# First repeat of a two-repeat graph layer: one tile in eight gets its rows from one-hot products, and the counting uses one PSUM bank

## The chip, the cores and the metric

The kernel runs on one core of a Trainium2 chip. The metric is the device time of one execution in microseconds, the lower the better. Engines are named as in the profile: PE is TensorE's products and PEld its weight loads, DVE is VectorE, ACT ScalarE, POOL GpSimd and SP SyncE, which only issues DMAs here.

## What is computed

A graph of 12500 nodes with 16 numbers each and 412500 edges (`src`, `dst`, sorted by `dst`). The layer makes of each edge's 13 attributes a 16x16 matrix, multiplies the source node's row with it, averages over the edges of a target node and feeds the mean to a GRU cell. It does this twice with the same matrices; then it adds a two-hop gather over the same edges.

```python
w = relu(edgefeats @ fnet_w1 + fnet_b1) @ fnet_w2 + fnet_b2
W = w.reshape(-1, nc, nc)
for _ in range(NREPEATS):                      # 2
    xj = hx[edge_src]
    m = jnp.einsum('ei,eio->eo', xj, W)
    agg = segment_sum(m, edge_dst) * inv_deg[:, None]
    hx = _gru_cell(agg, hx, ...)
x = _layernorm(x + hx)
msg = jnp.take(x, dst, axis=0); tmp = jnp.take(msg, dst, axis=0)
x = _layernorm(x + segment_sum(tmp, src))
```

## The kernel before

**Tiles.** 128 edges make a tile, eight tiles (`OT`) an octet, 16 octets (`OPB`) a block. There are 403 octets in 26 blocks (`HB`), the last of three octets. A window is eight octets. Each engine runs the same loop over blocks and octets (`block_of`), in the order in which the code is written; semaphores (`hold`) tie the engines together. Nothing else sets the order. `r` is the repeat, 0 or 1. The first two and last two blocks stand written out, those between run in a loop.

**An octet, engine by engine.** GpSimd gathers the source nodes' rows, one indirect DMA per tile, into `xg` (`gather`, L881), a ring of eight octets. VectorE multiplies these rows with the slot one-hots into `xo` (`spread_rows`, L1688: the *spread*), copies the next octet's slots to PSUM (`place_hots`, L1675), and makes one-hots for the counting (`hots`, L1626). TensorE turns the edge attributes (L1005, "the turn") and makes the hidden layer (L1019), both for octets ahead, then the edge sums of this octet (L1035, L1039; they wait for `xo_done` and for the hidden layer of this octet). ScalarE copies the turned attributes and the hidden layer (L1259, L1268), and then the edge sums (L1307, L1308).

**The counting.** The final two-hop sum is prepared as a histogram while the repeats run. In the first repeat each octet also counts an octet of the block before: ScalarE makes eight sign tiles (`sign_octet`, L1248), TensorE multiplies each with a one-hot (`count_octet`, L990, in bank 4 or 5 by turns), VectorE copies out (`counts_out`, L1640 to L1646), SyncE stores. In the second repeat only the first two blocks count. On VectorE `hots` stands ahead of `spread_rows`, and `counts_out` behind `place_hots`.

**Windows.** In octet 1 of each eight TensorE makes the window's sums (L1077, L1081) behind its count, in octet 3 the merge (L1095, L1099); VectorE makes the window's row one-hots (L1745) in octet 0.

**Rows by one-hots, second repeat only.** In blocks 2 to 24 (`B0` to `B1`) the last two tiles (`TP`) of each octet aren't gathered. Two octets make a group: 512 source numbers, spread to all partitions by one DMA (`src_load`). A node number splits in three bits in the middle and the rest. VectorE cuts the bits (`cut_bits`, L1715, L1716) and makes nine one-hots of 13 over the rest (`node_hots`, L1726), ScalarE the other four in two passes each (`act_hots`, L1293, L1298). TensorE multiplies them with the table `xt`, split in three bf16 parts: 39 products of 512 columns a group (`row_sums`, L1056). VectorE masks by the middle bits (`mask_rows`, L1733), TensorE folds (`row_folds`, L1066), ScalarE places the rows in `xg` (`place_rows`, L1279). The table is loaded into `xt_f` at the start of the second repeat and split on VectorE in block 0 (`split_rows`, L1701, L1704).

Of the kernel before, what the change touches and what calls it, by code (L numbers as in the profile page):

```python
# [25 lines left out]
I32 = mybir.dt.int32  # L26
BF16 = mybir.dt.bfloat16
# [3 lines left out]
P = 128  # L31
# [40 lines left out]
TP = 2  # L72
GE = 2 * TP * P
# [10 lines left out]
assert XH * P * XG >= NODES and XH * NC == P and GE <= 512  # L84
# [16 lines left out]
def program(nc, x, src, dst, ef, w1, b1, w2, b2, wih, whh, bih, bhh, out):  # L101
    with ExitStack() as ctx:
# [149 lines left out]
        node_hot = arena[:, 18560:21888].bitcast(BF16).rearrange("p (g e) -> p g e", g=XG)[:, :, 0:GE]  # L252
        src_all = arena[:, 21888:22912].bitcast(I32).rearrange("p (a e) -> p a e", a=2)[:, :, 0:GE]
        low_bits = arena[:, 22912:23424].bitcast(I32)[:, 0:GE]
        mid_bits = arena[:, 23424:24448].bitcast(I32).rearrange("p (a e) -> p a e", a=2)[:, :, 0:GE]
        own_rows = arena[:, 24448:24960][:, 0:GE]
        apart = arena[:, 24960:25472].bitcast(BF16).rearrange("p (a e) -> p a e", a=AH)[:, :, 0:GE]
# [166 lines left out]
        def group_of(r, b, o, ahead):  # L424

            if r == 0 or (isinstance(b, int) and not B0 <= b + (o + ahead) // OPB <= B1):
                return None
            return (b + (o + ahead) // OPB - B0) * BG + (o + ahead) % OPB // 2

        def by_hand(r, b):  # L430

            return OT - TP if r == 1 and not (isinstance(b, int) and not B0 <= b <= B1) else OT

        def rows_in(r, b, o):

            u, few = b * 2 + o // RING + 1, 16 * (OT - TP)
            before = 128 * r * NSLOT[o % RING]
            if r == 0 or (isinstance(b, int) and b < B0):
                return before + 128 * u
            if isinstance(b, int) and b > B1:  # L440
                return before + 128 * 2 * B0 + few * 2 * (B1 - B0 + 1) + 128 * (u - 2 * (B1 + 1))
            return before + 128 * 2 * B0 + few * (u - 2 * B0)
# [8 lines left out]
        def _(sp):  # L451
# [164 lines left out]
            def src_load(b, o, n):  # L616

                first = ((b + (o + 10) // OPB) * OPB + (o + 10) % OPB) * OT + OT - TP
                hold(sp, bits_cut, n + 1)
                sp.dma_start(src_all[:, o // 2 % 2 ^ 1, :].rearrange("p (a e) -> p a e", a=2),  # L620
                             src_spread(first)).then_inc(src_all_in[o // 2 % 2 ^ 1], 16)

            def src_spread(first):

                two = src[bass.ds(first * P, 2 * TE)].rearrange("(a e) -> a e", a=2)[:, 0:TP * P]
                return two.unsqueeze(0).to_broadcast([P, 2, TP * P])

# [15 lines left out]
            for r in range(REPEATS):  # L643
                def block_of(b, par, i):
                    for o in range(octets_in(b)):
                        q = b * OPB + o
                        n = group_of(r, b, o, 10)
                        if n is not None and o % 2 == 0:
                            src_load(b, o, n)
                        if r == 1 and isinstance(b, int) and (b, o) == (HB - 2, 13):  # L650
                            hold(sp, hwin_stored, 16 * (HOCT + 2))
                            hold(sp, rows_placed, NGROUPS + 2)
                            h_rows(0)
# [22 lines left out]
                with sp.If(flag > 0):  # L676
# [4 lines left out]
                    else:  # L681
                        hold(sp, table, 16)
                        hold(sp, xt_zero, 1)
                        full = NODES // P
                        sp.dma_start(xt_f[:, 0:full, :], hx_tab[0:full * P, :].rearrange("(h l) f -> l h f", l=P)
                                     ).then_inc(xt_in, 16)
                        sp.dma_start(xt_f[0:NODES - full * P, full, :], hx_tab[full * P:NODES, :]).then_inc(xt_in, 16)
# [262 lines left out]
        def _(pe):  # L950
# [43 lines left out]
            for r in range(REPEATS):  # L994
# [48 lines left out]
                def row_sums(n, par, part):  # L1043

                    gs = range(HALF) if part == 0 else range(HALF, XG)
                    if n is None:
                        return
                    hold(pe, node_hot_done, DHOT * n + DHOTS[part])
                    hold(pe, act_hot_done, AH * 2 * n + AH * (part + 1))
                    if part == 0:  # L1050
                        hold(pe, rows_placed, n + 1)
                        if isinstance(n, int) and n == 0:
                            hold(pe, xt_split, PARTS)
                    for g in gs:
                        for k in range(PARTS):
                            mm = pe.matmul(bank[2 + par][:, 0:GE], xt[:, k, g, :], node_hot[:, g, :],  # L1056
                                           start=(g == 0 and k == 0), stop=(g == XG - 1 and k == PARTS - 1))
                        mm.then_inc(node_hot_used, 1)

                def row_folds(n, par):  # L1060
# [4 lines left out]
                    for k in range(2 * TP):  # L1065
                        mm = pe.matmul(bank[2 + par][:, NC * k:NC * (k + 1)], own_rows[:, P * k:P * (k + 1)], fold[:, :],  # L1066
                                       start=True, stop=True)
# [34 lines left out]
                def block_of(b, par, i):  # L1102
                    known = isinstance(b, int)
                    for o in range(octets_in(b)):
# [7 lines left out]
                        if o % 2 == 0:  # L1112
# [895 lines left out]
```

## Time and profile before

| | us |
|---|---|
| median of 3 runs (7755.05 to 7759.39) | 7756.27 |
| the profiled execution | 7747.38 |
| its span | 7745.6 |

| stretch of the span | what runs |
|---|---|
| 0 to about 59 | set-up |
| 59 to about 4160 | first repeat's octets |
| about 4160 to 4280 | GRU cell, store and reload of the node table |
| about 4280 to 7540 | second repeat's octets; blocks 0 and 1 count |
| to the end | GRU cell, two-hop sum, norms |

The span runs from the first to the last instruction of the profiled execution. Busy times of the engines overlap. A granted clock of 1 is TensorE's 2.4 GHz, one of 0.5 its 1.2 GHz. "Issue" is idle time in which the engine waited for nothing that the profile shows.

### The profile page before, as it was taken

Reading aid. Unit: us, or ns where it says so; the run is one execution under the profiler, and the core shown is the slowest. Engines: PE = TensorE matmul, PEld = TensorE weight load, DVE = VectorE, ACT = ScalarE, POOL = GpSimd, SP = SyncE. Lnnn points to the kernel's source line nnn. Section 1 sums busy time; section 2 is a strip of 40 time slices with the busy share of each in tenths; the row PEclk is TensorE's granted clock in tenths of the full one; section 3 lists DMA queues with packets and bytes.
Section 4 is the critical chain, followed back from the end, with each engine's and each line's share of the span. In section 5 each row is a group of like instructions: output and inputs, shape, how many; then the busy total and the mean of one; then the engine's idle time right before and its main releaser. Section 6 shows DMA issues by size and latency. Waiting matters only on the chain.

```text
span 7745.6 us, 166222 instructions
## 1 busy us (share of the span) xinstructions
PE 5717.6 (74%) x46247; PEld 3719.4 (48%) x46247; DVE 3740.8 (48%) x10287; ACT 3259.5 (42%) x7565; POOL 5621.4 (73%) x5778
## 2 busy tenths in 40 slices
PE   2566666666666666666665469999999999999975
PEld 1444444444444444444444245555555555555555
DVE  2444444444444444444444435555555555555533
ACT  0455555555555555455553423333333333333321
POOL 5777777777777777777773777777777777777760
PEclk9666565666665666666666668988889888899875
DMA  5222222222222222222221212222222222222221
GB/s 57 32 38 38 38 36 38 38 38 36 38 37 39 36 37 38 37 37 38 37 38 29 45 34 43 44 43 42 45 42 44 43 43 42 43 42 45 42 53 41
DMA packets 1078668, 310.94 MB, mean 40 GB/s; under 512 B 821596, under 2 KB 1076180, under 8 KB 1076689
## 3 DMA queue, kind: packets, MB, share of 16 engines
q1 hardware_dynamic: 893991, 252.31, 16.5%
q0 software_dynamic: 183744, 47.27, 8.5%
q8 instruction: 455, 7.45, 0.4%
q14 instruction: 478, 3.92, 0.2%
HBM read 193.74 MB, written 105.78 MB: 39 GB/s over the span
## 4 chain that ended last, share of the span: by engine, by line
POOL 48%; PE 22%; issue 18%; DVE 6%; DMA 2%; SPq 1%; DVEq 1%; ACT 0%; POOLq 0%; ACTq 0%
POOL xg L881 48%; PE bank L990 5%; PE bank L1056 5%; PE bank L1081 3%; PE bank L1039 2%; DVE arena L1688 2%; DVE hot_phi L1626 2%; PE bank L1095 1%; PE bank L1197 1%; PE bank L1035 1%; DVE fresh L1641 1%; PE bank L1066 1%; DMA xg<-in_x,src_c 1%; DMA arena<-agg 0%; DMA hist<-zeros 0%
## 5 line engine op out<-in xcount | busy, mean ns | idle before, releaser
L881 POOL DMA_INDIRECT xg<-in_x,src_c x3224 | 3085.6, 957 | 1001.3 <-issue 974.0
L881 POOL DMA_INDIRECT xg<-hx_tab,src_c x2488 | 2495.6, 1003 | 830.4 <-issue 752.7
L1056 PE MATMUL bank<-arena 128*128 128x512 bf16 x7176 | 1771.7, 407 | 2.0 <-DVE arena L1726 1.3
L1248 ACT ACTIVATE arena<-steps_no,bias_c 128x401 bf16<-128x401 f32 x3224 | 1716.3, 620 | 16.2 <-DMA hx_tab<-arena 15.7
L1035 PE MATMUL bank<-slot_hot,xg 128*32 128x8 f32 x12896 | 296.4, 196 | 1769.9 <-DVE arena L1688 1769.1
L1035 PEld LDWEIGHTS bank<-slot_hot,xg 128*32 128x32 f32 x12896 | 234.8, 134 | 2141.9 <-issue 2134.4
L990 PE MATMUL bank<-arena,hot_phi 128*125 128x401 bf16 x3224 | 1242.8, 538 | 9.1 <-ACT arena L1248 6.9
L1688 DVE TENSOR_TENSOR arena<-bank,xg 128x1024 f32<-128x1024 f32 x806 | 981.0, 1217 | 536.4 <-DMA xg<-hx_tab,src_c 364.4
L1056 PEld LDWEIGHTS bank<-arena 128*128 128x128 bf16 x7176 | 731.3, 106 | 931.9 <-issue 264.1
L1307 ACT COPY x_sb<-bank 128x16 f32<-128x16 f32 x806 | 136.4, 169 | 2266.8 <-PE bank L1039 2265.2
L1640 DVE TENSOR_TENSOR h_most<-h_most,hwin 125x400 bf16<-125x400 bf16 x403 | 148.7, 369 | 1857.9 <-PE bank L990 1857.9
L990 PEld LDWEIGHTS bank<-arena,hot_phi 128*125 128x125 bf16 x3224 | 651.5, 213 | 534.4 <-issue 334.3
L1039 PE MATMUL bank<-arena,h_sb 128*32 128x128 f32 x12896 | 740.4, 363 | 3.7 <-issue 3.6
L1081 PE MATMUL bank<-w2x,arena 128*128 128x64 f32 x3264 | 728.9, 401 | 0.0
L1081 PEld LDWEIGHTS bank<-w2x,arena 128*128 128x128 f32 x3264 | 718.0, 311 | 0.0
L1726 DVE TENSOR_SCALAR arena<-arena,node_no 128x512 bf16<-128x512 int32 x1656 | 708.4, 491 | 6.5
L1259 ACT COPY eft<-bank 104x128 f32<-104x128 f32 x403 | 106.9, 265 | 1407.6 <-PE bank L1005 1407.1
L1626 DVE TENSOR_SCALAR hot_phi<-cols,phi_c 128x125 bf16<-128x125 f32 x3224 | 668.7, 297 | 26.4 <-issue 26.4
L1293 ACT ACTIVATE arena<-arena,away_no 128x512 bf16<-128x512 int32 x736 | 492.4, 720 | 36.5 <-issue 30.1
L1039 PEld LDWEIGHTS bank<-arena,h_sb 128*32 128x32 f32 x12896 | 457.3, 146 | 9.4 <-issue 5.5
L1298 ACT ACTIVATE arena<-arena 128x512 bf16<-128x512 bf16 x736 | 418.4, 618 | 0.0
L1019 PE MATMUL bank<-w1x,eft 105*128 105x256 f32 x806 | 378.6, 567 | 23.7 <-ACT h_sb L1268 23.3
(201 smaller groups left out, 4375.1 us busy)
## 6 DMA issues: line engine op xcount, KB each, us to landing
xg<-in_x,src_c POOLq DMA_INDIRECT x3224
h_tab<-h_sb SPq DMA_DIRECT2D x403, 128.0 KB
h_sb<-h_tab SPq DMA_DIRECT2D x403, 128.0 KB
arena<-in_src SPq DMA_DIRECT2D x184, 256.0 KB
xg<-hx_tab,src_c POOLq DMA_INDIRECT x2488
hist<-hwin SPq DMA_DIRECT2D x403, 97.7 KB
ef_sb<-in_edge_attr SPq DMA_DIRECT2D x100, 208.0 KB
arena<-hist SPq DMA_DIRECT2D x4, 2539.1 KB
```

Of the source, the lines that this page charges most:

```text
L881: pool.indirect_dma_start(out=xg[:, o % RING, k, 0:NC], out_offset=None, in_=rows_of, in_offset=bass.IndirectOffsetOnAxis(ap=src_c[:, par, ...
L990: mm = pe.matmul(bank[4 + o % 2][0:NP_, 0:NV + 1], hot_phi[:, o % 2, k, 0:NP_], signs[:, o % 2, k, 0:NV + 1], start=(k == 0), stop=(k == O ...
L1035: pe.matmul(bank[o % 2][XW * j:XW * (j + 1), col:col + NS], xg[:, o % RING, k, :], slot_hot[:, par, OT * o + k, :], start=True, stop=True, ...
L1039: mm = pe.matmul(bank[o % 2][HID * j:HID * (j + 1), P * g:P * (g + 1)], h_sb[:, o % HR, k, :], xo[:, o % 2, k, :], start=True, stop=True, ...
L1056: mm = pe.matmul(bank[2 + par][:, 0:GE], xt[:, k, g, :], node_hot[:, g, :], start=(g == 0 and k == 0), stop=(g == XG - 1 and k == PARTS - 1))
L1081: mm = pe.matmul(to[:, :, NC + 1:], sums[:, i::NC], w2x[:, i, :], start=(i == 0), stop=(i == NC - 1))
L1248: act.activation(signs[:, o % 2, k, 0:NV + 1], steps_no[:, :], ACT.Sign, bias=bias_c[:, par, OT * o + k:OT * o + k + 1]).then_inc(act_sign ...
L1293: act.activation(apart[:, k, :], low_bits[:, :], ACT.Abs, bias=away_no[:, g:g + 1]).then_inc(hot_apart, 1)
L1298: act.activation(node_hot[:, g, :], apart[:, k, :], ACT.Relu, bias=1.0, scale=-1.0).then_inc(act_hot_done, 1)
L1626: ins = dve.tensor_scalar(hot_phi[:, o % 2, k, 0:NP_], cols3[:, 0:NP_], phi_c[:, par, OT * o + k:OT * o + k + 1], None, ALU.is_equal)
L1688: dve.tensor_tensor(xo[:, o % 2, :, :].rearrange("p k (n i) -> p k n i", n=NS), hots_at(o).unsqueeze(3).to_broadcast([P, OT, NS, NC]), xg[ ...
L1726: ins = dve.tensor_scalar(node_hot[:, g, :], low_bits[:, :], node_no[:, g:g + 1], None, ALU.is_equal).then_inc(node_hot_done, 1)
```

## The change

The first repeat gets row groups as well, with one tile of eight (`TPS` is 1 in the first repeat and 2 in the second), so 256 numbers a group. All helpers take their place and size from the repeat. In the first repeat the one-hots of two groups share `node_hot` as halves (`hot_cols`), and products, folds and placing use bank 5 (`rows_bank`). The counting has bank 4 alone, and a count waits for the copy-out of the count before. The steps stand elsewhere in the octet than in the second repeat. VectorE's spread now stands ahead of the counting's one-hots in both repeats. The table is loaded from `x` and split in block 1, and again in the second repeat.

```diff
-TP = 2
-GE = 2 * TP * P
+TPS = (1, 2)
+GES = [2 * tp * P for tp in TPS]
...
-            return OT - TP if r == 1 and not (isinstance(b, int) and not B0 <= b <= B1) else OT
+            return OT if isinstance(b, int) and not B0 <= b <= B1 else OT - TPS[r]
...
+            return bank[2 + par] if r == 1 else bank[5]
...
+            return slice(0, GES[1]) if r == 1 else slice(GES[0] * par, GES[0] * (par + 1))
...
+                        if o % 2 == 0:
+                            src_load(r, b, o, 6 if r == 0 else 10)
+                        if r == 0 and isinstance(b, int) and (b, o) == (1, 0):
+                            hold(sp, xt_zero, 1)
+                            rows_load(x)
...
             def count_octet(q, o):
 
                 hold(pe, phi_hot, q + 1)
-                hold(pe, hwin_out, q + 1)
+                hold(pe, hwin_out, q + 2)
...
-                    mm = pe.matmul(bank[4 + o % 2][0:NP_, 0:NV + 1], hot_phi[:, o % 2, k, 0:NP_],
+                    mm = pe.matmul(bank[4][0:NP_, 0:NV + 1], hot_phi[:, o % 2, k, 0:NP_],
...
                             count_octet(counted_block(r, b) * OPB + o, o)
+                        if r == 0 and o % 2 == 1:
+                            row_sums(group_of(r, b, o, 3), (o + 3) // 2 % 2, (0, 1))
...
+                        if r == 0 and o % 2 == 0:
+                            row_folds(group_of(r, b, o, 2), (o + 2) // 2 % 2)
...
+                        if r == 0 and o % 2 == 1:
+                            place_rows(b, o, 1)
                         if r == 0:
                             if not (known and q + 2 >= HOCT):
                                 ef_out(q + 2, o)
...
+                        if r == 0 and o % 2 == 0:
+                            act_hots(b, o, 4, (0, 1))
...
-                        spread_rows(b, o)
-                        if not (last and o == LB_O - 1):
-                            place_hots(b + (o + 1) // OPB, (o + 1) % OPB, par if o < OPB - 1 else 1 - par)
+                        if r == 0 and o % 2 == 0:
+                            cut_bits(b, o, 4)
+                            node_hots(b, o, 4, (0, 1))
+                            mask_rows(b, o, 2)
                         if counting:
                             counts_out(cb * OPB + o, o)
-                        if r == 1 and known and b == 0 and o in (4, 6, 8):
+                        if known and b == 1 - r and o in (4, 6, 8):
                             split_rows(o // 2 - 2)
```

Places in the program. First TensorE, in the loop over the first repeat's blocks: the end of octet 1 and the start of octet 2, before. The turn follows the window's sums.

```order
L990 MATMUL bank<-arena,hot_phi 125x401
...
L1077 MATMUL bank<-ident,x_sb 128x4x17
L1081 MATMUL bank<-w2x,arena 128x4x16 x16
...
L1005 MATMUL bank<-ident,ef_sb 104x128
L1019 MATMUL bank<-w1x,eft 128x256
```

The same place of TensorE after; L1078 are the row sums, L1104 the window's sums, L1027 the turn, L1041 the hidden layer, L1089 the folds of an even octet.

```order
L1012 MATMUL bank<-arena,hot_phi 125x401
L111 ISA x2
L1078 MATMUL bank<-arena 128x256 x21
L111 REGISTER_ALU x2
L1078 MATMUL bank<-arena 128x256 x18
L111 REGISTER_ALU x2
L1100 MATMUL bank<-ident,x_sb 128x4x17
L1104 MATMUL bank<-w2x,arena 128x4x16 x16
L111 REGISTER_ALU x2
L1027 MATMUL bank<-ident,ef_sb 104x128
L1041 MATMUL bank<-w1x,eft 128x256
```

39 products have come in between the count and what follows it. ScalarE in the same loop, from the signs of octet 0 to those of octet 1, before:

```order
L1248 ACTIVATE arena<-steps_no,bias_c 128x401 x8
...
L1307 COPY x_sb<-bank 128x16
L1308 COPY arena<-bank 128x256
L1259 COPY eft<-bank 104x128
L111 REGISTER_ALU x2
L1268 ACTIVATE h_sb<-bank 128x256
```

And after, from the copy of octet 0's sums (L1339) to the signs of octet 1 (L1275); L1325 and L1329 are the row one-hots' two passes, L1306 the placing.

```order
L1339 COPY arena<-bank 128x256
...
L1325 ACTIVATE arena<-arena,away_no 128x256 x2
...
L1329 ACTIVATE arena<-arena 128x256
...
L1325 ACTIVATE arena<-arena,away_no 128x256 x2
...
L1306 COPY xg<-bank 128x2x16
L1286 COPY eft<-bank 104x128
...
L1295 ACTIVATE h_sb<-bank 128x256
L111 REGISTER_ALU
L1275 ACTIVATE arena<-steps_no,bias_c 128x401 x8
```

Eight passes and the placing stand between two octets' signs. VectorE at octet 0 before, and behind it after: the spread (L1688, L1726) and the counting's one-hots (L1626, L1664) change places, and bit cuts, nine one-hots and the mask stand ahead of the copy-out.

```order
L1626 TENSOR_SCALAR hot_phi<-cols,phi_c 128x125 x8
...
L1688 TENSOR_TENSOR arena<-bank,xg 128x1024
L1675 COPY bank<-slot_hot 128x64
```

The same octet on VectorE after:

```order
L1726 TENSOR_TENSOR arena<-bank,xg 128x1024
L1713 COPY bank<-slot_hot 128x64
L111 ISA
L1664 TENSOR_SCALAR hot_phi<-cols,phi_c 128x125 x8
...
L1755 TENSOR_SCALAR arena<-arena 128x256
L1756 TENSOR_SCALAR arena<-arena 128x256
...
L1771 TENSOR_SCALAR arena<-arena,node_no 128x256 x9
L111 ISA
L1781 SCALAR_TENSOR_TENSOR arena<-arena,mid_no,bank 128x256
```

What waits behind the new passes is the copy-out of the count.

## Rows read from the trace of the kernel before

**Rows 1.** The page's head: span.
```profile
span 7745.6 us, 166222 instructions
```

**Rows 2.** Busy us of each engine (x instructions) by stretch, granted clock, DMA.
```profile
59.00:4160.00 4101.00, 2657.53 (x20384) 1820.92 (x20384) 1921.18 (x6238) 2045.74 (x4781) 3110.23 (x3251) 0.63 0.29 38
...
1000.00:2000.00 1000.00, 668.00 (x5035) 456.77 (x5034) 480.88 (x1576) 516.55 (x1200) 758.60 (x793) 0.61 0.29 37
...
4700.00:7300.00 2600.00, 2444.17 (x21067) 1447.36 (x21066) 1425.23 (x3157) 959.70 (x2190) 1996.55 (x1981) 0.90 0.22 43
```

**Rows 3.** Groups of 1000 to 2000 us: busy, mean ns | idle before.
```profile
L881 POOL DMA_INDIRECT xg<-in_x,src_c x787 | 754.1, 958 | 239.9 <-issue 238.3 <-PE bank L1039 1.5
```

**Rows 4.** Waits of 1000 to 2000 us: total, times, longest us.
```profile
DVE h_most L1640 <- PE bank L990: 455.4, 98, 9.0
...
PE bank L1035 <- DVE arena L1688: 319.4, 80, 5.6
```

**Rows 5.** VectorE's timeline, first repeat: start, us, operation.
```profile
2510.95 1.22 DVE L1688 TENSOR_TENSOR arena<-bank,xg 128x1024 f32<-128x1024 f32 x1
2512.08 0.22 DVE L1675 COPY bank<-slot_hot 128x64 f32<-128x64 f32 x1
2516.66 0.37 DVE L1640 TENSOR_TENSOR h_most<-h_most,hwin 125x400 bf16<-125x400 bf16 x1 [4.36 <-PE bank L990]
...
2518.10 1.64 DVE L1626 TENSOR_SCALAR hot_phi<-cols,phi_c 128x125 bf16<-128x125 f32 x8
2519.66 1.22 DVE L1688 TENSOR_TENSOR arena<-bank,xg 128x1024 f32<-128x1024 f32 x1
```

**Rows 6.** TensorE's timeline, the same octet.
```profile
2507.57 0.42 PE L1005 MATMUL bank<-ident,ef_sb 128*104 128x128 f32 x1
...
2512.31 0.40 PE L1035 MATMUL bank<-slot_hot,xg 128*32 128x8 f32 x16 [3.86 <-DVE arena L1688]
```

**Rows 7.** TensorE's timeline, window sums and a merge.
```profile
2451.62 7.12 PE L1081 MATMUL bank<-w2x,arena 128*128 128x64 f32 x32
...
2475.91 1.76 PE L1095 MATMUL bank<-a_sb,arena 128*128 128x33 f32 x8
...
2482.17 0.43 PE L1005 MATMUL bank<-ident,ef_sb 128*104 128x128 f32 x1
```

**Rows 8.** VectorE's timeline, two spreads beside window sums.
```profile
2456.68 1.22 DVE L1688 TENSOR_TENSOR arena<-bank,xg 128x1024 f32<-128x1024 f32 x1
...
2470.59 1.22 DVE L1688 TENSOR_TENSOR arena<-bank,xg 128x1024 f32<-128x1024 f32 x1
```

**Rows 9.** TensorE's timeline, two turns of the edge attributes.
```profile
1507.33 0.30 PE L1005 MATMUL bank<-ident,ef_sb 128*104 128x128 f32 x1
...
1513.54 0.42 PE L1005 MATMUL bank<-ident,ef_sb 128*104 128x128 f32 x1
```

**Rows 10.** ScalarE's timeline between them: signs, copy of the sums.
```profile
1508.66 4.26 ACT L1248 ACTIVATE arena<-steps_no,bias_c 128x401 bf16<-128x401 f32 x8
...
1512.87 0.37 ACT L1308 COPY arena<-bank 128x256 f32<-128x256 f32 x1
```

**Rows 11.** Groups of the second repeat, 4700 to 7300 us.
```profile
L881 POOL DMA_INDIRECT xg<-hx_tab,src_c x1981 | 1997.9, 1009 | 603.8 <-issue 599.5 <-PE bank L1039 4.3
...
L1726 DVE TENSOR_SCALAR arena<-arena,node_no 128x512 bf16<-128x512 int32 x1489 | 637.6, 492 | 5.9
```

**Rows 12.** TensorE's timeline, second repeat: row sums, merge, slot product.
```profile
5014.68 4.04 PE L1056 MATMUL bank<-arena 128*128 128x512 bf16 x18
5018.56 0.97 PE L1095 MATMUL bank<-a_sb,arena 128*128 128x33 f32 x8
...
5021.92 0.31 PE L1035 MATMUL bank<-slot_hot,xg 128*32 128x8 f32 x16
```

**Rows 13.** ScalarE's timeline, second repeat: half of a group's one-hots.
```profile
5015.71 1.33 ACT L1293 ACTIVATE arena<-arena,away_no 128x512 bf16<-128x512 int32 x2 [0.46 <-PE bank L1056]
5016.95 1.13 ACT L1298 ACTIVATE arena<-arena 128x512 bf16<-128x512 bf16 x2
```

**Rows 14.** VectorE's timeline, splitting the table in the second repeat.
```profile
4326.96 1.02 DVE L1701 CAST arena<-arena 128x1664 bf16<-128x1664 f32 x1
4328.01 1.89 DVE L1704 TENSOR_TENSOR arena<-arena 128x1664 f32<-128x1664 f32 x1
```

More of the change, by code:

```diff
@@ L83 @@
 LOW = ~(7 * P) & 16383
[L84 removed]
+assert XH * P * XG >= NODES and XH * NC == P and GES[1] <= 512 and 2 * GES[0] <= 512
 KS = 4
@@ L682, in _ @@
                         hold(sp, table, 16)
[L683 to L687, printed above, removed]
+                        rows_load(hx_tab)
                         for q in range(HR):
@@ L1041, in edge_sums, with row_sums @@
                     mm.then_inc(octet_summed, 1)
-                def row_sums(n, par, part):
-                    gs = range(HALF) if part == 0 else range(HALF, XG)
+                def row_sums(n, par, parts):
                     if n is None:
                         return
[L1048 to L1058, printed above, removed]
+                    for part in parts:
+                        hold(pe, node_hot_done, DHOT * n + DHOTS[part])
+                        hold(pe, act_hot_done, AH * 2 * n + AH * (part + 1))
+                        if part == 0:
+                            hold(pe, rows_placed, n + (1 if r == 1 else 2))
+                            if first_group(n, r):
+                                hold(pe, xt_split, PARTS * (r + 1))
+                        for g in range(HALF) if part == 0 else range(HALF, XG):
+                            for k in range(PARTS):
+                                mm = pe.matmul(rows_bank(r, par)[:, 0:GES[r]], xt[:, k, g, :],
+                                               node_hot[:, g, hot_cols(r, par)],
+                                               start=(g == 0 and k == 0), stop=(g == XG - 1 and k == PARTS - 1))
+                            mm.then_inc(node_hot_used, 1)
                 def row_folds(n, par):
@@ L1729, in mask_rows, with node_hots @@
-                def mask_rows(n, par):
+                def node_hots(b, o, ahead, parts):
+                    n, par = group_of(r, b, o, ahead), (o + ahead) // 2 % 2
+                    if n is None:
+                        return
+                    for part in parts:
+                        if r == 1:
+                            hold(dve, node_hot_used, XG * n + (HALF if part == 0 else XG))
+                        elif not first_group(n, 0):
+                            hold(dve, node_hot_used, XG * n)
+                        for g in DGS[part]:
+                            dve.tensor_scalar(node_hot[:, g, hot_cols(r, par)], low_bits[:, 0:GES[r]], node_no[:, g:g + 1],
+                                              None, ALU.is_equal).then_inc(node_hot_done, 1)
@@ L1772, in block_of @@
                         cpar = 1 - par if r == 0 else par
+                        spread_rows(b, o)
+                        if not (last and o == LB_O - 1):
+                            place_hots(b + (o + 1) // OPB, (o + 1) % OPB, par if o < OPB - 1 else 1 - par)
                         if counting:
```

183 lines of the change are left out of this document (98 added, 85 removed).

## The prediction

> **What bounds the kernel now.** I read the busy shares by stretch first, then gathers and waits of a steady stretch, then the timelines of three engines over some octets, since the shares alone name no bound. Times are those of the profiled execution: its span is 7745.6 us [rows 1], it took 7747.4 us, 8.9 us under the median of the runs shown (7756.27), which I add at the end.
>
> In the first repeat GpSimd is busy 758.60 us in 1000, TensorE 668.00 at a granted clock of 0.61 [rows 2]. GpSimd looks as if it had a quarter of its time free. But each of its 787 gathers there stands 958 ns, and of the 239.9 us ahead of them 238.3 are issue, 1.5 a wait for TensorE [rows 3]: 994.0 / 787 = 1.263 us a gather, all its own. The 403 octets of the repeat take 4101 us [rows 2], **10.18 us an octet**; eight gathers are 10.10 of them. GpSimd paces.
>
> How far behind are the others? VectorE waited 455.4 us in 98 octets for the counting on TensorE, TensorE 319.4 us for VectorE's spread rows [rows 4]: a ring. One turn of it [rows 5]: spread at 2510.95, 4.36 us of waiting for the count, copy-out from 2516.66 to 2518.10, one-hots 1.64, the next spread at 2519.66: **8.71 us**. TensorE in such an octet turns and makes the hidden layer from 2507.57, then idles 3.86 us until the spread rows come [rows 6]. Windows stretch it: their sums (7.12 us) and their merge (2475.91 to 2482.17) stand between two octets' work [rows 7], and beside the sums two spreads stand 13.9 us apart [rows 8]. The ring's mean is thus hardly under the gathers' pace. This is what the change meets: it makes GpSimd faster and puts its work into the ring.
>
> **The change, part by part.**
>
> *Gathers.* 23 blocks of 16 octets get seven gathers for eight: 368 octets. GpSimd's pace would be 7 x 1.263 + 0.08 (what an octet has besides) = 8.92 us. Row one-hots on VectorE lengthen gathers: the mean is 1009 ns in the second repeat, where they run [rows 11], 51 ns more than in rows 3. They are half as wide here, so 0.025 x 7 = 0.2 us: **9.1 us**.
>
> *One-hots behind the spread.* 1.64 us leave the ring: 8.71 becomes 7.07. What is late next is ScalarE: its signs come behind its copy of the next octet's hidden layer. TensorE starts a turn at 1507.33 and the next one at 1513.54 [rows 9], with ScalarE's signs from 1508.66 to 1512.92 between them [rows 10] and the last count product behind. So about **6.3 us** is the least from turn to turn, however fast VectorE is.
>
> *Row sums on TensorE.* 39 products of 256 columns (13 one-hots by three parts) per two octets, behind the count of the odd octet and ahead of the next octet's turn, hidden layer and edge sums; two small folds behind the even one. In the second repeat 18 products of 512 columns take 4.04 us at the full granted clock [rows 12]: from the second product on 216 ns each, so 108 for half the columns, 39 of them 4.2 us; at half the clock 8.4. Those are the bounds. The mean clock is 0.61 in this repeat and 0.90 in the second, where TensorE is busy 94% [rows 2]. With row sums it comes between; I take 0.72, nearer the first, as the counting stays paced by the signs: **5.8 us** (4.2 / 0.72). (The Trainium skill, "TensorE: Matmul & The Clock Gate", Part 1, says that the throttled state is the default and sustained activity releases it. The two stretches agree in direction. By that rule taken to its end the row sums would cost 4.2 us, which is rival 2.)
>
> *Does TensorE's idle time take them?* Not where they stand. The 3.86 us gap lies between hidden layer and edge sums, the row sums ahead of both. While they run VectorE copies out and spreads, but the next signs wait for the hidden layer. So the full 6.3 us follow the row sums.
>
> *Row one-hots on ScalarE.* In every even octet eight passes of 256 columns follow the copy of the sums. In the second repeat four of 512 columns take 2.37 us, from 5015.71 to 5018.08 [rows 13]; eight of half the width cost 2.4 if cost goes by width, 4.7 if by the pass. ScalarE's copy of 256 columns takes 0.37 [rows 10], little over half of such a pass (1.33 and 1.13 for two), so I take **2.6**. They stand ahead of the odd octet's placing copy, turn copy, hidden layer and signs. From the even octet's turn: sums copied at 5.9 (1513.24), one-hots 8.5, placing (0.2, an estimate from the 0.37) 8.7, two copies 9.3, eight signs 13.6, last product and next turn **14.2**. Without this lag it is 6.3 + 7.07 = 13.4, so it costs 0.8 a pair.
>
> *Row one-hots on VectorE.* In the even octet, ahead of the copy-out: 12 passes of half width, from 0.21 (half of 637.6 / 1489, rows 11) to 0.49 us each, say 3.0 together, and the counting's one-hots, 1.64. From the spread that path is 1.22 + 0.22 + 1.64 + 3.0 = 6.1 us; the count it precedes ends about 5.8 + 6.3 - 1.5 = 10.6 us after the spread begins, since TensorE does the row sums first. Hidden. With row sums at 4.2 still hidden.
>
> *One bank for the counting.* A count now waits for the copy-out of the one before, which ends 1.5 us behind that count and ahead of the spread that the edge sums need anyway. Zero. *SyncE*: one load of 128 KB per two octets, queued ahead of the stores of hidden layer and counts; its wait is for bits cut octets ago, and its data have two octets to land. Zero. *Loading and splitting the table* in block 1: three casts and two subtractions, 1.89 us one of the latter [rows 14], some 7 us of VectorE, of which I count 4. *Second repeat*: same instructions, TensorE bound at 94%. Zero.
>
> *The sum.* A pair of octets takes 5.8 + 14.2 = 20.0 us, 10.0 an octet. Every eight octets come the window sums, 7.1, the merge, 3.4 at full clock (5018.56 to 5021.92, rows 12) to 6.3 at half [rows 7], say 4.7, and window one-hots on VectorE, 1.0: 12.8 / 8 = 1.6, now in full, since the slack that took a part of them is gone. A clock of 0.72 for 0.61 shortens turn, hidden layer and edge sums by 0.2. **11.4 us an octet** against 10.18: 1.22 x 368 = 449 us slower, plus 4. 7747.4 + 453 = 8200, with 8.9 for the median 8209; I say **8200**.
>
> **The rivals.**
> 1. *The gathers stay the bound* (faster): 7756 - 368 x 1.08 = **7359**. For it: GpSimd never waits now, and TensorE has a third of its time free. Against it: a pair would have to turn in 18.2 us with 3.2 for the windows, so in 15.0, where my least is 4.2 + 13.4 = 17.6. It needs the ring to overlap where I see it in series. (The Trainium skill, "SBUF — State Buffer", on who interferes with whom, has it that a VectorE pass in a two-port mode locks GpSimd's descriptor writing out for its whole length. The 51 ns a gather in rows 3 and 11 are far from that; by the rule in full, some 0.9 us an octet, this rival would give about 7630.) 11%, outcomes half-way included.
> 2. *The clock rises* as in the second repeat. Above a granted 0.85 the row sums cost 4.7 or less, the neighbours shrink, and the lag of 0.8 goes in part: 10.3 to 10.7 us an octet, **7800 to 7950**. 13%, of which 3 are for octets within 0.04 us of 10.18, no change.
> 3. *The row sums run at half clock*: 8.4 us, pair 22.6, 11.3 an octet and 1.6 for the windows: 12.9, **8760**. Window sums in fp32 and signs that pace the count speak for it. 10%.
>
> **How the numbers follow.** The forecast has 66%, from 10.7 to 12.1 us an octet, 7950 to 8465. To hold 8 in 10 the range reaches down over most of rival 2 and up towards rival 3: **7830 to 8560**. A measurement here tells 0.2% (16 us) from no change. Faster by more 11%, within 3%, slower 86%.
>
> **What would show it.** In the first repeat: GpSimd waits for edge sums at an octet's first gather, about 2 us an octet (rival 1: none); TensorE busy over 80% at a clock of 0.65 to 0.78; 39 row products in 4.7 to 7 us; behind an even octet ScalarE works without a wait from the signs through the row one-hots into the next signs. I am wrong if GpSimd still shows issue alone, or if two octets without a window stand under 17 us.

## The result, and the profile after

| | us |
|---|---|
| changed kernel, median of 4 runs (8198.84 to 8211.8) | 8205.19 |
| before, median of 4 runs (7755.05 to 7759.39) | 7756.69 |
| ratio, 95% interval | 1.0576 (1.056 to 1.0592) |
| span of the profiled execution, after and before | 8202.4, 7745.6 |

The change makes the kernel **slower by 5.8%**. The forecast was 8200 us. The page's head and the line of granted clocks, in 40 slices of the span:

```profile
span 8202.4 us, 194314 instructions
...
PEclk8677777777777777777777657989888989898875
```

The first repeat is longer, and its clock is higher than before, 0.72 for 0.61. Busy times and clock by stretch, which answer to [rows 2]:

```profile
1000.00:2000.00 1000.00, 815.76 (x6323) 555.47 (x6326) 572.61 (x1905) 579.88 (x1469) 596.93 (x614) 0.72 0.27 38
```

TensorE went from 668.00 to 815.76 us of 1000 at a granted clock of 0.72 for 0.61, GpSimd from 758.60 down to 596.93: 614 instructions for 793. Where does GpSimd's time go? The gathers of that stretch, as in [rows 3], and the waits, as in [rows 4]:

```profile
L903 POOL DMA_INDIRECT xg<-in_x,src_c x609 | 592.4, 973 | 402.8 <-PE bank L1061 208.5 <-issue 194.3
```

```profile
POOL xg L903 <- PE bank L1061: 208.5, 55, 8.9
...
PE bank L1057 <- DVE arena L1726: 92.0, 44, 3.3
DVE bank L1713 <- ACT rel_c L1250: 47.1, 6, 8.1
...
PE bank L1089 <- DVE arena L1781: 35.0, 6, 6.1
```

GpSimd now waits for TensorE's edge sums, 208.5 us where it waited 1.5. Its gathers no longer pace. TensorE waits for the spread 92.0 us for 319.4: its idle time is used, but the ring got longer all the same.

Where the time stands in the repeat: the 403 spreads of the first repeat, duration, first and last start.

```profile
L1726 DVE TENSOR_TENSOR arena<-bank,xg x403: 1203/1215/1226, 77.1 to 4605.5; 128x1024 f32<-128x1024 f32 x135
```

From 77.1 to 4605.5 us, 4528 us for 402 steps; before the whole stretch of octets was 4101 us [rows 2]. The second repeat keeps its pace: in 2600 us of it stand 1983 gathers after, 1981 before [rows 2, 11].

```profile
4800.00:7400.00 2600.00, 2329.92 (x20088) 1391.06 (x20089) 1365.51 (x3091) 934.63 (x2135) 1995.77 (x1983) 0.87 0.20 42
```

One pair of octets on TensorE, the ones numbered 12 and 13 in their block. It begins with the row sums (L1078) of octet 11; then come the even octet's turn (L1027), its hidden layer (L1041) and its count (L1012), the odd octet's turn and count, and the next row sums:

```profile
2003.49 4.56 PE L1078 MATMUL bank<-arena 128*128 128x256 bf16 x39
...
2011.16 0.30 PE L1027 MATMUL bank<-ident,ef_sb 128*104 128x128 f32 x1
2011.30 0.60 PE L1041 MATMUL bank<-w1x,eft 105*128 105x256 f32 x2
...
2013.15 0.35 PE L1012 MATMUL bank<-arena,hot_phi 128*125 128x401 bf16 x1 [0.56 <-ACT arena L1275]
...
2017.46 0.44 PE L1027 MATMUL bank<-ident,ef_sb 128*104 128x128 f32 x1
...
2021.49 0.40 PE L1057 MATMUL bank<-slot_hot,xg 128*32 128x8 f32 x16 [2.74 <-DVE arena L1726]
...
2022.71 0.48 PE L1003 MATMUL bank<-ident,key_t 128*128 128x128 f32 x1
...
2023.20 2.89 PE L1012 MATMUL bank<-arena,hot_phi 128*125 128x401 bf16 x8
2025.88 5.30 PE L1078 MATMUL bank<-arena 128*128 128x256 bf16 x39
2031.01 0.27 PE L1027 MATMUL bank<-ident,ef_sb 128*104 128x128 f32 x1
```

The row sums stand 4.56 and 5.30 us. From the even octet's turn to the odd one's it is 2017.46 - 2011.16 = 6.30 us, with every count product waiting for a sign (the 0.56 and, seven times more, 0.16 or 0.17 ahead of each). From the odd octet's turn to its row sums it is 2025.88 - 2017.46 = 8.42, of which the block's key turns (from 2022.71 on) take 0.49. ScalarE over the same pair:

```profile
2012.38 4.26 ACT L1275 ACTIVATE arena<-steps_no,bias_c 128x401 bf16<-128x401 f32 x8
...
2016.59 0.36 ACT L1339 COPY arena<-bank 128x256 f32<-128x256 f32 x1
2016.86 0.91 ACT L1325 ACTIVATE arena<-arena,away_no 128x256 bf16<-128x256 int32 x2
...
2019.29 0.70 ACT L1329 ACTIVATE arena<-arena 128x256 bf16<-128x256 bf16 x2
2019.90 0.16 ACT L1306 COPY xg<-bank 128x32 f32<-128x32 f32 x1
2019.96 0.26 ACT L1286 COPY eft<-bank 104x128 f32<-104x128 f32 x1
2020.12 0.39 ACT L1295 ACTIVATE h_sb<-bank 128x256 f32<-128x256 f32 x1
2020.39 4.26 ACT L1275 ACTIVATE arena<-steps_no,bias_c 128x401 bf16<-128x401 f32 x8
...
2031.43 0.27 ACT L1286 COPY eft<-bank 104x128 f32<-104x128 f32 x1 [6.02 <-PE bank L1027]
```

From the signs at 2012.38 to those that begin at 2020.39 there is no wait: sums copied, one-hots from 2016.86 to 2019.99, placing, two copies, signs. Behind the odd octet's signs and the copies that follow them it then idles 6.02 us until the turn behind the row sums.

This pair is one of the quicker ones. Two even octets of the next block, numbers 4 and 6:

```profile
2099.75 0.43 PE L1027 MATMUL bank<-ident,ef_sb 128*104 128x128 f32 x1
2099.98 1.06 PE L1041 MATMUL bank<-w1x,eft 105*128 105x256 f32 x2
...
2107.02 0.43 PE L1027 MATMUL bank<-ident,ef_sb 128*104 128x128 f32 x1
...
2118.73 0.27 PE L1027 MATMUL bank<-ident,ef_sb 128*104 128x128 f32 x1
...
2130.95 1.00 PE L1089 MATMUL bank<-fold,arena 128*128 128x16 f32 x4 [5.78 <-DVE arena L1781]
2131.79 0.43 PE L1027 MATMUL bank<-ident,ef_sb 128*104 128x128 f32 x1
```

From turn to turn octet 4, behind a merge, takes 7.27 us, its hidden layer 1.06 us where octet 12's took 0.60: the lower clock. Octet 6 takes 13.06 us, since the folds wait for the mask. Over the 183 pairs of blocks 2 to 24 the mean from the even octet's turn to the odd one's is 7.7 us, from there to the row sums 7.8, and a whole pair takes 22.9.

### The profile page after: what moved, and what is told of

The parts are those of the page before. It is cut to its first block, busy times and chain, and to the rows that moved or that the text cites. A ratio compares the mean times of both kernels' runs of the same rounds, so it can differ in the third digit from the quotient of the medians.

```text
span 8202.4 us, 194314 instructions
## 1 busy us (share of the span) xinstructions
PE 6686.1 (82%) x54159; PEld 4369.0 (53%) x54159; DVE 4363.0 (53%) x12500; ACT 3751.1 (46%) x9221; POOL 5316.2 (65%) x5410
## 4 chain that ended last, share of the span: by engine, by line
PE 35%; POOL 32%; issue 15%; ACT 8%; DVE 7%; DMA 1%; DVEq 1%; SPq 1%; ACTq 0%; POOLq 0%
POOL xg L903 32%; PE bank L1078 11%; PE bank L1012 9%; ACT arena L1275 7%; PE bank L1104 5%; PE bank L1061 3%; DVE arena L1726 2%; PE bank L1118 2%; PE bank L1041 2%; PE bank L1057 1%; PE bank L1224 1%; DVE fresh L1679 1%; DVE arena L1771 1%; PE bank L1122 0%; PE bank L1027 0%
## 5 line engine op out<-in xcount | busy, mean ns | idle before, releaser
L903 POOL DMA_INDIRECT xg<-in_x,src_c x2856 | 2773.6, 971 | 1681.1 <-issue 920.9
L1078 PE MATMUL bank<-arena 128*128 128x256 bf16 (+1 forms) x14352 | 2664.6, 347 | 9.6 <-issue 9.4
L1078 PEld LDWEIGHTS bank<-arena 128*128 128x128 bf16 x14352 | 1469.9, 105 | 1109.6 <-issue 318.2
L1275 ACT ACTIVATE arena<-steps_no,bias_c 128x401 bf16<-128x401 f32 x3224 | 1716.9, 622 | 15.7 <-DMA hx_tab<-arena 15.7
L1012 PE MATMUL bank<-arena,hot_phi 128*125 128x401 bf16 x3224 | 1335.0, 503 | 177.8 <-ACT arena L1275 168.4
L1726 DVE TENSOR_TENSOR arena<-bank,xg 128x1024 f32<-128x1024 f32 x806 | 983.0, 1220 | 721.6 <-DMA xg<-hx_tab,src_c 526.8
L1771 DVE TENSOR_SCALAR arena<-arena,node_no 128x256 bf16<-128x256 int32 (+1 forms) x3312 | 1181.4, 425 | 320.6 <-PE bank L1078 267.6
L1012 PEld LDWEIGHTS bank<-arena,hot_phi 128*125 128x125 bf16 x3224 | 573.0, 184 | 905.5 <-issue 815.2
L1325 ACT ACTIVATE arena<-arena,away_no 128x256 bf16<-128x256 int32 (+1 forms) x1472 | 827.0, 611 | 115.5 <-DVE arena L1756 61.5
L1104 PE MATMUL bank<-w2x,arena 128*128 128x64 f32 x3264 | 729.9, 394 | 0.0
L1104 PEld LDWEIGHTS bank<-w2x,arena 128*128 128x128 f32 x3264 | 717.3, 310 | 0.0
L1329 ACT ACTIVATE arena<-arena 128x256 bf16<-128x256 bf16 (+1 forms) x1472 | 679.7, 511 | 0.0
L1664 DVE TENSOR_SCALAR hot_phi<-cols,phi_c 128x125 bf16<-128x125 f32 x3224 | 669.8, 295 | 0.0
L1089 PE MATMUL bank<-fold,arena 128*128 128x16 f32 x2208 | 372.8, 297 | 134.4 <-DVE arena L1781 134.4
L1089 PEld LDWEIGHTS bank<-fold,arena 128*128 128x128 f32 x2208 | 357.7, 239 | 193.6 <-issue 184.7
```

The source lines that it names most:

```text
L903: pool.indirect_dma_start(out=xg[:, o % RING, k, 0:NC], out_offset=None, in_=rows_of, in_offset=bass.IndirectOffsetOnAxis(ap=src_c[:, par, ...
L1012: mm = pe.matmul(bank[4][0:NP_, 0:NV + 1], hot_phi[:, o % 2, k, 0:NP_], signs[:, o % 2, k, 0:NV + 1], start=(k == 0), stop=(k == OT - 1))
L1078: mm = pe.matmul(rows_bank(r, par)[:, 0:GES[r]], xt[:, k, g, :], node_hot[:, g, hot_cols(r, par)], start=(g == 0 and k == 0), stop=(g == X ...
L1089: mm = pe.matmul(rows_bank(r, par)[:, NC * k:NC * (k + 1)], own_rows[:, P * k:P * (k + 1)], fold[:, :], start=True, stop=True)
L1104: mm = pe.matmul(to[:, :, NC + 1:], sums[:, i::NC], w2x[:, i, :], start=(i == 0), stop=(i == NC - 1))
L1275: act.activation(signs[:, o % 2, k, 0:NV + 1], steps_no[:, :], ACT.Sign, bias=bias_c[:, par, OT * o + k:OT * o + k + 1]).then_inc(act_sign ...
```

## The experiments

Each was timed beside the kernel before on the same chip (7749 to 7754 us there).

**The order and the one bank alone.** The kernel before, with these parts of the change.

```diff
                         cpar = 1 - par if r == 0 else par
+                        spread_rows(b, o)
+                        if not (last and o == LB_O - 1):
+                            place_hots(b + (o + 1) // OPB, (o + 1) % OPB, par if o < OPB - 1 else 1 - par)
                         if counting:
...
-                        spread_rows(b, o)
-                        if not (last and o == LB_O - 1):
-                            place_hots(b + (o + 1) // OPB, (o + 1) % OPB, par if o < OPB - 1 else 1 - par)
...
-                hold(pe, hwin_out, q + 1)
+                hold(pe, hwin_out, q + 2)
...
-                    mm = pe.matmul(bank[4 + o % 2][0:NP_, 0:NV + 1], hot_phi[:, o % 2, k, 0:NP_],
+                    mm = pe.matmul(bank[4][0:NP_, 0:NV + 1], hot_phi[:, o % 2, k, 0:NP_],
```

> The kernel before with two parts of the change alone: VectorE's spread and slot copy stand ahead of the counting's one-hots, and the counting has one bank. My theory (gathers pace the first repeat before, the ring is just under them): no change, 7740 to 7775 us. Rival (the slot copy, which waits for ScalarE in two octets of a block, now holds the one-hots and so the count up): about 12 us per block, 8000 or more.

7748 us, ratio 0.9997 (0.9988 to 1.0007): no change. Its waits between 1000 and 2000 us:

```profile
DVE arena L1688 <- DMA xg<-in_x,src_c: 172.2, 68, 5.3
```

VectorE's spread waits in 68 octets for gathered rows, 172.2 us, where the kernel before waits so in 8, 7.8 us: there the ring was too late for it in most octets. So taking 1.64 us out of the ring did make it faster, and the gathers kept the time where it was: they were the bound before.

**A third of the row products.** The first repeat leaves out two of the table's three bf16 parts.

```diff
-                            for k in range(PARTS):
+                            for k in range(PARTS if r == 1 else 1):
...
```

> The changed kernel, but in the first repeat only one of the three bf16 parts of the table is multiplied, 13 products a group in place of 39 (the sums lose precision there). If the row sums lie in series in the ring, as I forecast, 26 x 0.124 us go per pair of octets, 184 pairs: 593 us less, or some 485 if the clock falls back to what it was: 7610 to 7730. If they are in part hidden behind VectorE or ScalarE: over 7900.

7696 us, ratio 0.993 (0.9914 to 0.9947): 509 us less than the changed kernel, in the range for row sums in series. 509 / 184 pairs is 2.8 us for 26 products, 106 ns each, where the changed kernel's trace has 124 (208.2 us for 1677 of them). The clock is a little lower, 0.70 here between 1000 and 2000 us; that it took the difference back is likely, not shown.

```profile
1000.00:2000.00 1000.00, 776.30 (x5973) 505.51 (x5972) 666.03 (x2208) 663.66 (x1680) 686.15 (x707) 0.70 0.31 44
```

**Six gathers for seven.** The seventh tile of an octet isn't gathered in the first repeat and keeps old rows, so the sums are wrong; the kernel serves for its time alone.

```diff
-            return OT if isinstance(b, int) and not B0 <= b <= B1 else OT - TPS[r]
+            return OT if isinstance(b, int) and not B0 <= b <= B1 else OT - 2
...
```

> The changed kernel, but in blocks 2 to 24 of the first repeat only six tiles of an octet are gathered (the seventh keeps rows of an older octet). If the ring is the bound, a seventh of GpSimd's work goes for nothing: 8180 to 8210. If the gathers or their contention still count: 368 x 1.26 = 464 us less, 7740, or a part of it.

8204 us, ratio 1.0591 (1.0573 to 1.0608), the changed kernel's. The time of the gather left out became wait: 359.2 us in 1000 for the 208.5 above.

```profile
POOL xg L903 <- PE bank L1061: 359.2, 88, 9.6
```

**ScalarE's one-hots in the odd octet.** The load of the source numbers and VectorE's cuts stand two octets earlier for it.

```diff
-                        if r == 0 and o % 2 == 0:
-                            act_hots(b, o, 4, (0, 1))
+                        if r == 0 and o % 2 == 1:
+                            act_hots(b, o, 5, (0, 1))
...
-                            cut_bits(b, o, 4)
-                            node_hots(b, o, 4, (0, 1))
                             mask_rows(b, o, 2)
+                            cut_bits(b, o, 6)
+                            node_hots(b, o, 6, (0, 1))
```

> The changed kernel with ScalarE's row one-hots in the odd octet, behind the copy of the sums, where ScalarE idles during the row sums, and not in the even one ahead of the next signs; load and bit cuts stand two octets earlier for it, VectorE's mask ahead of the cuts. By my term for ScalarE's lag (0.8 us a pair forecast, 3.1 us of one-hots measured where I took 2.6, so up to 1.3): 150 to 240 us less, 7965 to 8055. If the lag costs nothing, since VectorE's way to the edge sums is as late: 8190 to 8210.

8125 us, ratio 1.0487 (1.047 to 1.0505): 80 us less, half of the least that I had expected. The one-hots' place costs 0.4 us a pair. That VectorE's mask, now first, took the rest away was a possible reason, and was tried:

```diff
+                def mid_of(r, o, ahead):
+
+                    k = (o + ahead) // 2 % 4
+                    if r == 1:
+                        return mid_bits[:, k % 2, 0:GES[1]]
+                    return mid_bits[:, k // 2, GES[0] * (k % 2):GES[0] * (k % 2 + 1)]
...
-                            mask_rows(b, o, 2)
                             cut_bits(b, o, 6)
                             node_hots(b, o, 6, (0, 1))
+                            mask_rows(b, o, 2)
```

> e9_act (8125) with the same four places and the mask last. In e9_act the mask hardly waits (2.7 us in 1000), so I expect no change, 8110 to 8130: the term for ScalarE's lag is then 80 us in the whole, 0.4 a pair. If cuts and one-hots behind the mask hid half of it: 8040 to 8080.

8128 us, ratio 1.0487 (1.0469 to 1.0504): no change, so 80 us it is. In this last run's trace the way from the odd octet's turn to the row sums is 0.7 to 1.4 us shorter than in the changed kernel behind three of a block's eight turns (those of octets 3, 5 and 15) and hardly shorter behind the others: there something else ends as late, and what it is stays open.

**The row sums in the gap.** On TensorE alone, from behind the odd octet's count to ahead of the even octet's edge sums.

```diff
+                        if r == 0 and o % 2 == 0:
+                            row_sums(group_of(r, b, o, 2), (o + 2) // 2 % 2, (0, 1))
                         edge_sums(b, o, par)
...
-                        if r == 0 and o % 2 == 1:
-                            row_sums(group_of(r, b, o, 3), (o + 3) // 2 % 2, (0, 1))
```

> The changed kernel with the row sums moved on TensorE alone: from behind the count of the odd octet to between hidden layer and edge sums of the even octet that follows. My statement that TensorE's idle time does not take them where they stand: there the next signs start ahead of them, so turn to turn of that octet is 1.5 + 4.8 + 1.3 + 2.8 = 10.4 in place of 4.8 + 6.3 = 11.1, and ScalarE's one-hots end ahead of the count, so that their lag goes too (0.4 a pair by the run before): 1.1 to 1.9 us a pair, 200 to 350 us less, 7855 to 8005. If place makes no difference and TensorE's total of work decides: 8190 to 8210.

7869 us, ratio 1.0154 (1.0138 to 1.0171): 336 us less for the same work, with the clock between 1000 and 2000 us at 0.78 where it was 0.72. TensorE's timeline in octet 2 of a window:

```profile
2011.63 0.42 PE L1027 MATMUL bank<-ident,ef_sb 128*104 128x128 f32 x1
...
2012.70 5.48 PE L1078 MATMUL bank<-arena 128*128 128x256 bf16 x39
2018.11 0.31 PE L1057 MATMUL bank<-slot_hot,xg 128*32 128x8 f32 x16
...
2018.81 1.75 PE L1012 MATMUL bank<-arena,hot_phi 128*125 128x401 bf16 x8
2020.42 0.59 PE L1089 MATMUL bank<-fold,arena 128*128 128x16 f32 x4
```

The count takes 1.75 us for 3.9 in the changed kernel (2013.15 to 2017.00 above): the signs were made while the row sums ran, and no product waits for one.

**The same, with ScalarE's one-hots in the odd octet**, the two edits above together:

> Row sums between hidden layer and edge sums of the even octet, as in e4_gap (7869), and ScalarE's one-hots in the odd octet as in e9_act. It tells the two steps between e4_gap and e6_split (7566) apart. If the place alone frees ScalarE (its one-hots end ahead of the count in e4_gap), the one-hots' octet is worth nothing more: 7850 to 7880, and the 303 us between e4_gap and e6_split belong to sharing the row sums out over both octets. If ScalarE's lag is still there in e4_gap: about 80 us less, 7790, as between the changed kernel and e9_act.

8037 us, ratio 1.0361 (1.0343 to 1.0378): 168 us *more*, which neither theory had. Waits, and VectorE's timeline:

```profile
PE bank L1057 <- DVE arena L1726: 225.9, 46, 6.0
...
DVE arena L1781 <- PE bank L1078: 171.6, 40, 8.9
```

```profile
2005.17 1.68 DVE L1664 TENSOR_SCALAR hot_phi<-cols,phi_c 128x125 bf16<-128x125 f32 x8
2015.14 0.48 DVE L1781 SCALAR_TENSOR_TENSOR arena<-arena,mid_no,bank 128x256 f32<-128x256 int32 x1 [8.29 <-PE bank L1078]
2016.02 0.29 DVE L1755 TENSOR_SCALAR arena<-arena 128x256 int32<-128x256 int32 x1 [0.39 <-DVE arena L1781]
...
2016.71 2.83 DVE L1771 TENSOR_SCALAR arena<-arena,node_no 128x256 bf16<-128x256 int32 x9 [0.20 <-DVE arena L1756]
2019.46 0.35 DVE L1678 TENSOR_TENSOR h_most<-h_most,hwin 125x400 bf16<-125x400 bf16 x1
```

The mask (L1781) waits 8.29 us for the row sums, now in its own octet, and cuts, one-hots and the copy-out of the count stand behind it. The edit had put it first because cuts of a group two ahead overwrite the bits that it reads. With four places for the bits and the mask last, as in the diff above:

> e5_gap_act (8037, where e4_gap has 7869) with VectorE's mask behind cuts and row one-hots again, as in e4_gap; the middle bits get four places in place of two for it, since cuts now come ahead of the mask that reads them. The trace of e5_gap_act shows the mask waiting up to 8.9 us for the row sums (171.6 us in 1000), with cuts, one-hots and the copy-out of the count queued behind it, and TensorE waiting 225.9 us for the next spread. If that queue is the cause of the 168 us: 7840 to 7880. If it is ScalarE's one-hots in the odd octet, late for the row sums: 8000 to 8040.

7886 us, ratio 1.0179 (1.0162 to 1.0196): 151 of the 168 us are gone, a little over the range that I gave (7880). The queue behind the mask was the cause. The 17 us left over the kernel with the row sums in the gap alone lie at the edge of what can be told from no change: the two ratios' intervals overlap. Moving ScalarE's one-hots to the odd octet thus gains nothing there; the lag was no longer there to be saved.

**Row sums in both gaps**, 21 products in the odd octet and 18 in the even one, ScalarE's one-hots in the odd one (mask first):

```diff
+                        if r == 0 and o % 2 == 1:
+                            row_sums(group_of(r, b, o, 3), (o + 3) // 2 % 2, (0,))
                         if r == 0 and o % 2 == 0:
-                            row_sums(group_of(r, b, o, 2), (o + 2) // 2 % 2, (0, 1))
+                            row_sums(group_of(r, b, o, 2), (o + 2) // 2 % 2, (1,))
...
```

> Row sums between hidden layer and edge sums in both octets of a pair, 21 products in the odd and 18 in the even one, and ScalarE's one-hots in the odd octet. By my ring each octet then takes 1.5 + 2.4 + 1.3 + 2.8 = 8.0 us and 0.3 for the folds, 1.6 for windows and 0.4 for the slot copy's waits: 10.2, so 8205 less 368 x 1.2: 7740 to 7830. If the total of TensorE's work decides, as in the changed kernel: 8100 or more. If waits on VectorE's mask come in: between.

7566 us, ratio 0.9766 (0.975 to 0.9782): faster than before, and 174 us under the range. Against the run with all row sums in one gap and the mask first (8037) only the sharing out over both octets differs, and it is worth 471 us. My forecast had left the clock at 0.72; here it is 0.84:

```profile
1000.00:2000.00 1000.00, 835.83 (x7434) 620.47 (x7433) 689.40 (x2237) 691.28 (x1709) 697.95 (x730) 0.84 0.33 45
```

```profile
2005.02 1.82 PE L1012 MATMUL bank<-arena,hot_phi 128*125 128x401 bf16 x8
...
2007.78 2.45 PE L1078 MATMUL bank<-arena 128*128 128x256 bf16 x21
```

TensorE is granted 0.84 at 83.6% busy, and a count takes 1.82 us where 2.89 stands in the changed kernel's timeline above. The 21 row products stand as forecast (2.45 us for 2.4). That the clock made up the 174 us is the nearest reading; nothing here changed the clock alone.

**The slot copy later.** On VectorE `place_hots` moved from behind the spread to ahead of the copy-out; once in the changed kernel, once in the kernel with row sums in both gaps.

```diff
-                        if not (last and o == LB_O - 1):
-                            place_hots(b + (o + 1) // OPB, (o + 1) % OPB, par if o < OPB - 1 else 1 - par)
...
+                        if not (last and o == LB_O - 1):
+                            place_hots(b + (o + 1) // OPB, (o + 1) % OPB, par if o < OPB - 1 else 1 - par)
                         if counting:
                             counts_out(cb * OPB + o, o)
```

> The changed kernel with VectorE's slot copy moved ahead of the copy-out, behind one-hots, cuts and mask. The trace shows folds that wait 6 us each for the mask in one octet of a block (35.0 us in 1000), since VectorE stands at the slot copy: 100 to 165 us less, 8040 to 8105. If ScalarE's late copy of the turned indices is waited for anyway: 8190 to 8210.

8116 us, ratio 1.0474 (1.0457 to 1.0492): 89 us less than the changed kernel, a saving a little smaller than the 100 us that I expected at least.

> The run before with VectorE's slot copy moved from behind the spread to ahead of the copy-out, behind one-hots, mask and cuts, so that its wait for ScalarE in octets 6 and 13 holds none of them up. It takes 0.4 us an octet by the folds' wait for the mask (35 us in 1000): 9.8 us an octet, 7600 to 7690, faster than the kernel before the change. If the slot copy's wait only moves to the copy-out: as the run before.

7476 us, ratio 0.965 (0.9634 to 0.9666): another 90 us, and 124 below the range, which stood on the one before it.

**Window sums in the gap too**, added to the kernel just above: from behind octet 1's count to ahead of octet 2's edge sums, in the first repeat.

```diff
+                        if r == 0 and o % WO == 2 and window_before(b, o) is not None:
+                            window_sums(window_before(b, o), (o // WO + 1) % 2, b * OPB + o // WO * WO)
                         edge_sums(b, o, par)
...
-                        if w is not None and o % WO == 1:
+                        if w is not None and r == 1 and o % WO == 1:
```

> e7_split_late (7476) with the first repeat's window sums moved on TensorE from behind the count of octet 1 to between hidden layer and edge sums of octet 2. The spreads beside the sums stand 15.2 us apart there, the gathers need 9.1 an octet, and the repeat has 9.42. If the sums' place matters as that of the row sums does, the next signs start ahead of them, 4 us less per window; the gathers stop it at 9.1 to 9.2: 60 to 110 us less, 7365 to 7415. If GpSimd's own pace is what is left already: 7465 to 7485.

**7375 us, ratio 0.9512 (0.9496 to 0.9528)**: the best version, 4.9% faster than before and 830 us faster than the changed kernel, with the same products, one-hots and gathers as the changed kernel. What bounds it, between 1000 and 2000 us:

```profile
POOL xg L903 <- issue: 238.0, 781, 0.3
```

```profile
L903 POOL DMA_INDIRECT xg<-in_x,src_c x785 | 753.3, 960 | 239.3 <-issue 238.0 <-PE bank L1061 1.2
```

785 gathers of 960 ns in 1000 us, 238.0 us of issue ahead of them and 1.2 us of wait: 1.264 us a gather. GpSimd paces again, at seven gathers an octet. That is 7 x 1000 / 785 = 8.92 us an octet, the pace that the prediction had for gathers alone. Over all 368 octets of blocks 2 to 24 the mean is 9.12 us.

## Why the prediction was right, point by point

- *Gathers pace before, the ring is just under them*: shown by the order alone, which freed the ring and moved the time by nothing.
- *Gathers lengthen by 0.2 us an octet, 9.1*: the mean rose from 958 to 973 ns in the changed kernel and to 960 in the fastest, so 0.01 to 0.1 us. Too high, with no weight in the sum. (The Trainium skill, "SBUF — State Buffer", on who interferes with whom, has VectorE's two-port passes lock GpSimd's descriptor writing out in full; by the prediction's estimate from that rule an octet's gathers would have grown by 0.9 us, 130 ns each, and no run here shows it: the 2 to 15 ns measured decide.) Rival 1, the gathers' pace, is where the fastest kernel ended: 7375, where 7359 stood.
- *The full 6.3 us follow the row sums, paced by the signs*: **right in place, too short in size**. The 6.30 of the pair shown above holds in two of a block's eight even octets (12 and 14). In octets 2, 4 and 10, where window sums or a merge stand ahead and the clock is the lower one, it is 7.2 to 7.3, and in octet 6 it is 12.9. The mean is 7.7, so 1.4 us a pair are missing.
- *Row sums 5.8 us a pair*: **mis-sized**. The trace has 39 x 124 ns = 4.8. The clock in the stretch was as forecast (0.72), but it isn't spread evenly: 124 ns a product lies near the 108 of the full clock, far from the 216 of the half one, so the row sums got mostly the full one. 1.0 us a pair, 177 us too much in the sum. The row products of the 184 pairs, alone:

```profile
379.00:4577.50 4198.50, 889.26 (x7176) 737.81 (x7176) 0.72 0.27 39
```

  That they lie in series is shown by a third of them and by moving them.
- *ScalarE's one-hots 2.6 us, 0.8 a pair lost*: the passes take 3.1. The way that the term stands in, from the odd octet's turn to its row sums, is 7.8 in the mean, where 7.9 stood (14.2 - 6.3). But moving the one-hots away gave back only 80 us, 0.4 a pair, so for the other half something else ends as late.
- *VectorE's one-hots hidden*: **wrong in one octet of a block**. I had left out the slot copy. In octet 6 it waits for ScalarE's turned indices (8.1 us at most), and with the new order the counting's one-hots, cuts, row one-hots and mask stand behind that wait; TensorE's folds then wait up to 6.1 us for the mask (35.0 in 1000). That is the 12.9 us of octet 6. Moving the slot copy gave 89 us, which the sum lacked.
- *The one bank, SyncE's load, the second repeat: zero*: shown for the bank with the order; the second repeat's pace is the same; the load was not tried alone.
- *Windows in full*: 12.8 us for eight octets was too much; window sums and merge take 10.4 between row sums and the turns behind them. Their place matters too, 101 us for the sums in the fastest kernel.

So 8200 against 8205 is closer than the terms were, and that is luck. By pair of octets, mean of the 183 in blocks 2 to 24, from the starts of their row sums and turns in the changed kernel's trace:

| us a pair | forecast | measured |
|---|---|---|
| row sums | 5.8 | 4.8 |
| even octet's turn to the odd one's | 6.3 | 7.7 |
| odd octet's turn to the row sums | 7.9 | 7.8 |
| window sums and merge, their share | 3.2 | 2.6 |
| taken off for a higher clock | 0.4 | in the rows above |
| sum | 22.8 | 22.9 |

The path was the forecast one: the row sums lie in series, the signs follow, and GpSimd waits, 208.5 us over 87 octets or 2.4 an octet where about 2 stood. Row sums and windows that were too dear made up for an even octet that was too cheap, by the slot copy's wait in octet 6 and by the lower clock in others.

## What to carry to other kernels

Idle time of an engine can be used only where it lies. 39 products in TensorE's gap between hidden layer and edge sums, and the window sums with them, disappear behind the gathers. Moving the row sums alone out of the place ahead of the step that ScalarE's signs start from gave 336 us, the clock's rise from 0.72 to 0.78 included. Before work is added to an in-order engine, look at what each step releases elsewhere, put the releasing step first and fill behind it. And where a wait stands in a queue, move what doesn't need it ahead: the slot copy and the mask held up work of others by 90 and 151 us.

## What I had not expected

The granted clock changed with the place of the same work: 0.72 for the first repeat with the row sums behind the count, 0.84 with the same products in both gaps, 0.89 in the fastest kernel (rows below, stretch 1000 to 2000 us). A count of eight products went from 2.89 to 1.82 us between the first two. TensorE's busy share rose as well, 81.6%, 83.6% and 86.8%, but it doesn't settle the clock: with the slot copy later alone TensorE is busy 84.8% at 0.71, and with the row sums in one gap and the mask first 75.5% at 0.77. Why the places differ stays open. (The Trainium skill, "TensorE: Matmul & The Clock Gate", Part 1, has sustained activity release the throttle; the three kernels named first agree in direction, the busy shares of the other two do not order that way.) I had taken one mean clock for all work, and the two kernels with row sums in both gaps came out faster than I forecast.

The fastest kernel, then the changed one with the slot copy later, then the row sums in one gap with the mask first:

```profile
1000.00:2000.00 1000.00, 867.51 (x8018) 649.32 (x8017) 741.50 (x2411) 739.68 (x1844) 758.91 (x792) 0.89 0.35 49
```

```profile
1000.00:2000.00 1000.00, 848.21 (x6500) 579.31 (x6492) 593.79 (x1973) 587.18 (x1493) 615.02 (x632) 0.71 0.28 40
```

```profile
1000.00:2000.00 1000.00, 754.68 (x6634) 578.05 (x6632) 618.49 (x2021) 625.18 (x1531) 617.29 (x646) 0.77 0.29 41
```
